# B's diagonal matrices built through a DRAM scratch by DMA, and z's gate applied with ScalarE's Silu

### What is the reference?

```python
xz = jnp.einsum('bld,ed->bel', hidden_states, W_in)
x, z = jnp.split(xz, 2, axis=1)
xc = jax.nn.silu(conv1d(x) + conv_b)                 # causal, 4 taps
x_dbl = jnp.einsum('bdl,ed->ble', xc, W_x)
dt, Bm, Cm = jnp.split(x_dbl, [DT_RANK, DT_RANK + D_STATE], axis=-1)
delta = jax.nn.softplus(jnp.einsum('blr,dr->bdl', dt, W_dt) + b_dt)
A = -jnp.exp(A_log)
def step(state, inp):
    d_t, b_t, c_t, u_t = inp
    dA = jnp.exp(d_t[..., None] * A)
    state = dA * state + (d_t * u_t)[..., None] * b_t[:, None, :]
    y_t = jnp.einsum('bdn,bn->bd', state, c_t)
    return (state, y_t)
y = scan(step) + D * xc
y = y * jax.nn.silu(z)
out = jnp.einsum('bdl,ed->ble', y, W_out) + b_out
```

### What was edited?

From the second group on the diagonal matrices are no longer computed by POOL. A scratch in DRAM (b_scr, 2 MB) is cleared once, from a zeroed buffer of h; then, in each group, eight DMAs write B's 8,192 values onto the diagonals (scatter: 64 partitions by 16 states each, four bytes apiece), and four DMAs load the matrices back, one quad of states each (diag_load, 512 KB). PE waits for these loads; the first group is still built by POOL.

For z, ACT copies the projection out of PSUM (Copy in place of Tanh), and a later Silu in place makes the gate: one z tile together with u's Silus at slot 12, and three at slot 20, in a visit of its own with two table loads. DVE's instruction for z and the scaling of w_out fall away. PE's z matmuls come one tile earlier in the order (z of the first tile of a group is made in the group before), and the ring of z has 6 buffers in place of 5. The buffer du moves into a part of the arena that is used only after the scan, which makes room for the longer ring.

```diff
...
-DA_RING, H_RING, DIAG_RING, U_RING, DELTA_RING, SZ_RING = 3, 5, 5, 6, 5, 5
+DA_RING, H_RING, DIAG_RING, U_RING, DELTA_RING, SZ_RING = 3, 5, 5, 6, 5, 6
+
+
+DIAG = QT * NS * SEQ
...
-        du = sb("du", [P, 2, GT])
+        du = hand.part["hv"].rearrange("p (r t) -> p r t", r=2)
...
-        PE_Z, ACT_Z, DVE_Z = (2, 14, 16, 18), (3, 15, 17, 19), (3, 15, 17, 19)
+        PE_Z, ACT_Z, ACT_Z_GATE = (2, 14, 16, 18), (3, 15, 17, 19), 20
...
+                sp.wait_ge(h_zero, 1)
+                for nq in range(4):
+                    sp.dma_start(b_scr[0:P * DIAG].rearrange("(p r f) -> r p f", r=4, f=DIAG // 4)[nq],
+                                 h[:, 0].rearrange("p b n t -> p (b n t)")).then_inc(cleared, 16)
+
+                def scatter(g):
+
+                    for b in range(2):
+                        lines = b_scr[b * SEQ * DIAG:b * SEQ * DIAG + SEQ * (DIAG + 1)].rearrange("(p f) -> p f", f=DIAG + 1)[:, 0:DIAG].rearrange(
+                            "p (q n t) -> p q n t", q=QT, t=SEQ)
+                        for tau in range(QT):
+                            sp.dma_start(lines[:, tau, :, 0], b_of[b * SEQ:(b + 1) * SEQ, tau, :], allow_slow_non_contiguous=True).then_inc(scattered, 16)
+
+                def diag_load(g, nq):
+                    at = 4 * g + nq
+                    gone, there = divmod(at - DIAG_RING, 4)
+
+                    sp.wait_ge(bu_ready, SLOTS * gone + 24 + 2 * there + 2)
+                    sp.dma_start(diag[:, at % DIAG_RING].rearrange("p q n t -> p q (n t)"),
+                                 b_scr[0:P * DIAG].rearrange("(p q n t) -> p q (n t)", q=QT, n=NS, t=SEQ)[:, :, nq * QN * SEQ:(nq + 1) * QN * SEQ]).then_inc(diag_in[nq], 16)
+
...
+                        if g:
+
+                            sp.wait_ge(xp_copied, 2 * g + 2)
+                            if g == 1:
+                                sp.wait_ge(cleared, 64)
+                            if g > 1:
+                                for nq in range(4):
+                                    sp.wait_ge(diag_in[nq], 16 * (g - 1))
+                            scatter(g)
                         sp.wait_ge(c_stored, 32 * g + 32)
                         for nq in range(2):
+                            if g:
+                                if nq == 0:
+                                    sp.wait_ge(scattered, 128 * g)
+                                diag_load(g, nq)
...
                         for nq in range(2, 4):
+                            if g:
+                                diag_load(g, nq)
...
-                        pe.wait_ge(diag_ready, 4 * j + nq + 1)
+                        if j:
+                            pe.wait_ge(diag_in[nq], 16 * j)
+                        else:
+                            pe.wait_ge(diag_ready, nq + 1)
...
-                def z_input(j, c, i):
-
-                    if c == 0 and i >= 0:
+                def z_input(k, at, i):
+
+                    if at == 0 and i >= 0:
                         pe.wait_ge(back_copied, 4 * i + 2)
-                    elif c == 1 and i >= 0:
+                    elif at == 1 and i >= 0:
                         pe.wait_ge(post_sum, 4 * i + 4)
-                    elif c:
-                        pe.wait_ge(zgated, 4 * j + c)
+                    elif k:
+                        pe.wait_ge(z_copied, k)
+                    else:
+                        pe.wait_ge(wwt_copied, 1)
+                    j, c = divmod(k, CI)
                     for tau in range(QT):
                         for kd in range(KD):
...
-                    if m in PE_Z:
-                        z_input(j, PE_Z.index(m), i)
...
-                    if j == 0:
-
-                        pe.wait_ge(wwt_copied, 1)
...
+                        if m in PE_Z and 0 <= CI * j + 1 + PE_Z.index(m) < CI * NG:
+                            z_input(CI * j + 1 + PE_Z.index(m), PE_Z.index(m), i)
...
-                    if m == ACT_U:
-                        if g:
-                            nc.scalar.preload_act_table_set("silu_and_others")
-                        for k in range(4 * g, 4 * g + CI):
-                            act.wait_ge(conv_done, k + 1)
-                            nc.scalar.activation(u[:, k % U_RING, :], u[:, k % U_RING, :], ACT.Silu).then_inc(u_ready, 1)
-                        nc.scalar.preload_act_table_set("exp_and_others")
...
 
-                            act.wait_ge(diag_ready, 4 * g)
+                            if g == 1:
+                                act.wait_ge(diag_ready, 4)
+                            else:
+                                act.wait_ge(scattered, 128 * (g - 1))
...
-                        nc.scalar.preload_act_table_set("exp_and_others")
+                        if m != ACT_Z_GATE:
+                            nc.scalar.preload_act_table_set("exp_and_others")
                     for c in (0, 1):
                         if m == ACT_DU[c]:
                             copy_du(4 * g + c, bank_p)
 
+                def silu(j, m):
+                    if m == ACT_U:
+                        ks, us = range(CI * j + 1, CI * j + 2), range(CI * (j + 1), min(CI * (j + 2), CI * NG))
+                    elif m == ACT_Z_GATE:
+                        ks, us = range(CI * j + 2, min(CI * j + 5, CI * NG)), ()
+                    else:
+                        return
+                    if j >= 0 or m == ACT_Z_GATE:
+                        nc.scalar.preload_act_table_set("silu_and_others")
+                    for k in ks:
+                        if k >= 0:
+                            act.wait_ge(z_copied, k + 1)
+                            nc.scalar.activation(sz[:, k % SZ_RING, :], sz[:, k % SZ_RING, :], ACT.Silu).then_inc(z_done, 1)
+                    for k in us:
+                        act.wait_ge(conv_done, k + 1)
+                        nc.scalar.activation(u[:, k % U_RING, :], u[:, k % U_RING, :], ACT.Silu).then_inc(u_ready, 1)
+                    nc.scalar.preload_act_table_set("exp_and_others")
+
                 def scan_piece(j, m, i):
-                    if m in ACT_Z:
-                        c = ACT_Z.index(m)
-                        k = 4 * j + c
+                    if m in ACT_Z and 0 <= CI * j + 1 + ACT_Z.index(m) < CI * NG:
+                        k = CI * j + 1 + ACT_Z.index(m)
                         act.wait_ge(z_ready, k + 1)
                         if k >= SZ_RING:
 
                             act.wait_ge(out_ready, 4 * ((k - SZ_RING) // CI) + 4)
-                        nc.scalar.activation(sz[:, k % SZ_RING, :], bank_q[:], ACT.Tanh, scale=0.5).then_inc(tz_ready, 1)
+                        nc.scalar.activation(sz[:, k % SZ_RING, :], bank_q[:], ACT.Copy).then_inc(z_copied, 1)
+                    if j < 0:
+                        return
                     for c, bank in ((2, bank_p), (3, bank_r)):
...
-                        if 0 <= j < NG:
-                            scan_piece(j, m, i)
+                        scan_piece(j, m, i)
...
+                        silu(j, m)
...
+                nc.gpsimd.memset(h[:, 0], 0.0).then_inc(h_zero, 1)
...
-                            if m == POOL_DIAG_OWN[3]:
+                            if j == 0 and m == POOL_DIAG_OWN[3]:
...
-                                if m == POOL_DIAG[nq]:
+                                if g == 0 and m == POOL_DIAG[nq]:
...
                     if s == 0:
 
                         dve.wait_ge(zero_ready, 1)
+                        dve.wait_ge(cleared, 64)
                     if half == 0:
...
-                    dve.wait_ge(zgated, k + 1)
+                    dve.wait_ge(z_done, k + 1)
                     nc.vector.tensor_tensor(sz[:, k % SZ_RING, :], y[:], sz[:, k % SZ_RING, :], ALU.mult).then_inc(gated, 1)
...
-
-                def scan_piece(j, m):
-                    if m in DVE_Z:
-                        c = DVE_Z.index(m)
-                        k = 4 * j + c
-                        dve.wait_ge(tz_ready, k + 1)
-                        nc.vector.scalar_tensor_tensor(sz[:, k % SZ_RING, :], sz[:, k % SZ_RING, :], 1.0, bank_q[:], ALU.add, ALU.mult).then_inc(zgated, 1)
...
-                            nc.vector.tensor_scalar(w_out[:], w_out[:], 0.5, None, ALU.mult)
...
-                        if 0 <= j < NG:
-                            scan_piece(j, m)
...
+    b_scr = dram("b_scr", (P * DIAG + SEQ,))
...
```

More of the change, by code:

```diff
@@ L161, in pe @@
                 else:
-                    pe.wait_ge(self.zgated, 4 * k + 4)
+                    pe.wait_ge(self.z_copied, min(4 * k + 5, 4 * NG))
                 nc.tensor.matmul(self.banks[i][:, 0:self.H], self.ones_bd[:], cut, start=True, stop=True)
@@ L264, in load_over_states, with mamba @@
         sp.dma_start(self.w_o, self.io["w_o"]).then_inc(self.out_in, 16)
-def mamba(nc, io, x_out, xT_out, c_scr, s_acc, w_dram, hand):
+def mamba(nc, io, x_out, xT_out, c_scr, b_scr, s_acc, w_dram, hand):
     with ExitStack() as ctx:
@@ L328, in mamba @@
```

(18 more changed lines are left out.)

### What did one profiled run look like?

How to read it: one execution, slowest core, us unless ns; L and a number is a source line. 1 busy time by engine, 2 the same in 40 slices (tenths; PEclk the granted TensorE clock), 3 DMA queues, 4 the chain that set the end, 5 groups by cost and what they waited for, 6 DMA issues and landing times. The chain is left out here.

```text
span 1057.8 us, 17427 instructions; the slowest of 8 cores (1053.2 to 1057.8 us)
## 1 busy us (share of the span) xinstructions
PE 933.5 (88%) x6894; PEld 729.5 (69%) x6896; DVE 859.3 (81%) x869; ACT 628.9 (59%) x990; POOL 835.9 (79%) x541
## 2 busy tenths in 40 slices
PE   4789999999999999999999999999988986988334
PEld 1567777877787778777877787777877775955212
DVE  3198998889889898989889898988877956667786
ACT  2857765686668665867586668567855511523224
POOL 0498899999999998999899989999999952031611
PEclk9899999999999999999999999999999996998557
DMA  6500170036002501340142015100620027100000
GB/s 148 140 21 1 36 195 2 1 102 180 1 12 76 155 1 31 100 111 1 42 121 80 1 42 157 43 21 2 190 65 11 1 87 219 41 1 1 1 1 20
DMA packets 39872, 65.11 MB, mean 62 GB/s; under 512 B 21616, under 2 KB 28528, under 8 KB 35056
## 3 DMA queue, kind: packets, MB, share of 16 engines
q1 hardware_dynamic: 39792, 64.01, 21.6%
HBM read 60.07 MB, written 3.93 MB: 61 GB/s over the span
## 5 line engine op out<-in xcount | busy, mean ns | idle before, releaser
L1007 POOL TENSOR_TENSOR m_h<-m_h,m_c_b 128x1024 f32<-128x1024 f32 x255 | 596.5, 2367 | 39.2 <-DVE m_h L1114 39.2
L1114 DVE TENSOR_TENSOR_SCAN m_h<-arena,m_bu 128x1024 f32<-128x1024 f32 x256 | 571.3, 2272 | 68.4 <-PE m_bu L493 59.8
L832 ACT ACTIVATE arena<-m_delta,m_a_neg 128x504 f32<-128x504 f32 x512 | 330.5, 706 | 56.3 <-DVE m_h L1114 56.1
L512 PE MATMUL m_y<-m_ident,m_h 128*128 128x128 f32 x2048 | 272.5, 276 | 11.9 <-POOL m_h L1017 10.3
L493 PE MATMUL m_bu<-arena,m_duT 64*128 64x256 f32 x2048 | 267.7, 395 | 17.0 <-DVE m_h L1114 16.7
L512 PEld LDWEIGHTS m_y<-m_ident,m_h 128*128 128x128 f32 x2048 | 227.8, 141 | 79.3 <-issue 71.5
L493 PEld LDWEIGHTS m_bu<-arena,m_duT 64*128 64x128 f32 x2048 | 184.6, 187 | 70.8 <-DVE m_h L1114 32.2
L1036 POOL TENSOR_TENSOR arena<-m_ident,m_xp 128x1024 f32<-128x1024 f32 x32 | 60.9, 1906 | 13.0 <-ACT m_xp L896 13.0
L566 PE MATMUL m_bank_q<-m_w_in,m_xg 128*128 128x128 f32 x512 | 62.6, 275 | 0.3 <-DVE m_sz L1143 0.3
L566 PEld LDWEIGHTS m_bank_q<-m_w_in,m_xg 128*128 128x128 f32 x512 | 59.7, 192 | 0.8 <-DVE m_sz L1143 0.5
L658 PE MATMUL m_bank_q<-m_w_out,m_sz 128*128 128x256 f32 x224 | 53.5, 382 | 0.0
(11 more groups left out here) (324 smaller groups left out, 1139.9 us busy)
## 6 DMA issues: line engine op xcount, KB each, us to landing
m_c_b<-c_scr SPq DMA_DIRECT2D x32, 1024.0 KB, 7.0
m_xg<-in_xT SPq DMA_DIRECT2D x32, 128.0 KB, 3.9
m_xtok<-in_x SPq DMA_DIRECT2D x8, 512.0 KB, 8.8
m_cg<-in_cT SPq DMA_DIRECT2D x8, 512.0 KB, 7.4
w_ternary<-m_tern_w SPq DMA_DIRECT2D x8, 256.0 KB, 4.2
t_w<-w_ternary SPq DMA_DIRECT2D x2, 1024.0 KB, 6.4
m_w_in<-in_w_in SPq DMA_DIRECT2D x2, 512.0 KB, 6.2
m_tern_w<-in_w_fc SPq DMA_DIRECT2D x4, 256.0 KB, 3.5
```

Source lines behind the costliest of these rows:

```text
L512: last = nc.tensor.matmul(tile_of(y[:], 2 * half + b), h[:, s % H_RING, b, n], ident[:], start=(m % 8 == 0 and n == 0 and b == 0), stop=(m ...
L832: nc.scalar.activation(dA[:, block_no % DA_RING, :, n, :, 1:], by_tile(delta[:, k % DELTA_RING, :])[:, :, :, 1:], ACT.Exp, scale=a_neg[:, ...
L1007: nc.gpsimd.tensor_tensor(h[:, s % H_RING], h[:, s % H_RING], c_b[:, nq].rearrange("p n (h b t) -> p h b n t", h=2, t=P)[:, half], ALU.mul ...
L1114: nc.vector.tensor_tensor_scan(h[:, s % H_RING].rearrange("p b n t -> p (b n t)"), dA[:, block_no % DA_RING, half * 2:half * 2 + 2].rearra ...
```

### How long did it take before?

| what | before |
|---|---|
| median of 3 runs | 1060.98 us (1060.31 to 1061.38) |
| the profiled execution's own time | 1059.78 us |
| its span, slowest core (5) | 1057.8 us (cores: 1053.2 to 1057.8) |
| busy: PE, DVE, ACT, POOL | 933.5, 859.3, 628.9, 835.9 us |
| POOL's product of the states with C (L1007) | x255, 2367 ns each |
| DVE's scan (L1114) | x256, 2272 ns each |
| ACT's decays (L832) | x512, 706 ns each |
| PE's sums over the states (L512) | x2048, 272.5 us busy |
| PE's bu matmuls (L493) | x2048, 267.7 us busy |
| load of C's rows (m_c_b) | 1024 KB each, 7.0 us from issue to landing |

### Did it help?

The edit cost 4.4% of the run time.

| | before | after |
|---|---|---|
| median | 1061.18 us (4 runs) | 1109.14 us (1104.36 to 1112.9, 4 runs) |
| ratio | | 1.0445, 95% interval 1.0409 to 1.0481 |
| profiled execution: span of the slowest core | 1057.8 us | 1110.4 us |
| start of the first scan | 48.01 us | 51.45 us |
| start of the last run of scans | 845.71 us | 904.71 us |

The change makes the kernel 4.5% slower, some 47 us. The scans run from 48.01 us to about 855 us in the kernel before.

A forecast was written before the change was run, and what follows sets the result against it. The prediction took PE and POOL to share the scan's limit, POOL alone in the last group. Gains of 10 and 2 us less costs of 1 and 3 us made -8 us: 1053 us, range 1040 to 1066.

The forecast's parts named there:

- The DMA path: Each group's scatter and load: eight transfers of 1,024 four-byte elements landing in about 13 slots, some 40 us; no row prices them.
- the sum: Whole kernel: -10 -2 +1 +3 = -8 us, giving 1053 us.
- 10 us on seven groups: Scan, seven groups: 1 to 2 us a group recovered by taking diagonal builds off POOL, 10 us.
- 2 us on the last: Last group: POOL sets the pace there, but only one build leaves it, 2 us gained.
- PE's gaps behind DVE: Scan: PE's waits of 0.26 and 0.42 us behind DVE's scan stay as they are.
- 1 to 2 us a group: Scan, each group: time recovered from PE's waits, including waits hidden between matmuls.
- one build for the last group: Last group: only one of POOL's diagonal builds, 1.9 us each, leaves it, worth 2 us.
- near 93%: Scan: POOL's busy share after losing about 7.6 us of builds a group, from 106.55 of 110 us.
- grow by 3 us: Prologue: ACT is on the chain there, so z's visit with two table loads costs about 3 us.
- the 1 us kept for PE's matmuls at slot 24: Scan: PE's delta matmuls at slot 24 follow ACT's slot 23, delayed by the slot 20 visit; 1 us loss.
- the 4 us that the prediction gave it: z's added work on ACT: losses of 1 us for the delta matmuls and 3 us in the prologue.
- The risk: DMA path: 20 us beyond the window in every group starves TensorE, about 1190 us; slower overall had chance 0.23.

### Why was the prediction wrong?

The main cause of the outcome, 4.5% slower, is the scatter of B onto the diagonals: 8,192 four-byte elements in each of seven groups. With the scatter taken out and everything else kept, the full 2 MB of loads a group included, the kernel is faster than before (ratio 0.9898, interval 0.9839 to 0.9957), against 1.0445 with it. Both of its sides count. Its traffic, with no load waiting for it, gives 1.0184, some 30 us over the kernel without a scatter; the wait for it in SP's order adds the other 28. The two fall differently. From POOL's norm step in one group to that in the next, a stretch takes 101.58 us without the scatter (mean of the 8 cores). The traffic alone makes the first such stretch 113.48 us, the second 103.77 and the fifth 101.63; with the wait they are 118.37, 108.54 and 108.41 us.

1. **The DMA path was left out of the sum; this is the step that failed.** The prediction asked only whether the eight transfers would land within 13 slots, some 40 us, and priced the case that they overrun that window by 20 us. They did not overrun it: the scatter went out at 347.2 us and its wait was over at 371.5 us, 24 us later. The window was the wrong measure. PE asked for the first matrix at 377.9 us, 31 us behind the scatter's start and not 40, and had to wait until 379.8, as the load behind the scatter takes 8.3 us more. And in SP's order the wait stands ahead of all that the next group needs. Counted from POOL's norm step in the group (at 333.04 us, in the kernel before at 302.94), the first load of C's rows goes out at 39.0 us where it went out at 31.7, and the first load of a diagonal at 38.4 us where it goes out at 15.4 with no scatter to wait for. They now start together, with x's and the context's loads behind them: 7.3 MB that take until about 404 us. The third diagonal load goes out only 2.7 us later than without the scatter (46.5 us behind the norm step against 43.8), but takes 20.3 us to land in place of 9.6, and PE waits 5.06 us for it. PE waits 7.7 us in all there, two of its blocks run at a lower clock behind such waits for 3.5 us more, and the stretch takes 113.06 in place of 101.96 us.

2. **No row priced a four-byte element, and the prediction took that as a tail, not as a term.** In the trace after, between 347 and 372 us, the queue ran 8,480 packets whose durations add up to 340 us (0.851 x 16 x 25 us), 40 ns each in the mean, for 32 KB. That is no fixed price, as the durations overlap and differ: where no load waits for the same eight transfers the queue's mean is 60 ns in one group (341 to 372 us, 9,284 packets, share 1.130) and 23 ns in another (231 to 262 us, 9,176 packets, share 0.432). What holds is the time: 24 us from the first issue to the end of the wait, of which the packets fill about 16 and the last 8 pass with the DMA engines all but idle. The page "DMA: Bandwidth & Descriptors" of the Trainium skill says in its "Rules for kernel authors" that a last dimension which is not contiguous lowers to one descriptor per element; by that rule the trace agrees, with 8,480 packets where eight transfers of 1,024 elements were issued.

3. **The loads' volume was not at fault alone.** With the scatter and its wait kept and loads of 32 KB in place of 512 KB the ratio is 1.0136, and the third to fifth stretches are 102.15, 101.59 and 103.13 us in the mean; with full loads and no scatter it is 0.9898. So the 2 MB cost nothing that shows where they can start when their buffers come free, and some 33 us where they must all start late; and the wait costs little in those stretches where little has to be loaded behind it.

4. **The order is not what saves it.** With C's rows 0 and 1 ahead of the wait and the four diagonal loads first behind it, the ratio is 1.0376. The diagonals' first load then still waits for the scatter's end: it goes out 38.8 us behind POOL's norm step, as in the changed kernel (38.4).

5. **The gain from POOL: the total was near by luck, its place was not.** The prediction put 10 us on seven groups and 2 us on the last, for what POOL gives up. With POOL's builds left out of the kernel before, and nothing in their place, it is 10 us less (ratio 0.9902, interval 0.9863 to 0.9941). But the full groups shrink from 101.96 to 101.65 us, since PE is busy 99.73 of them; the stretch that begins at slot 15 of the next to last group and ends at slot 15 of the last shrinks from 101.80 to 95.84 us. The reading that PE's gaps behind DVE stay was right (19.8 us of such waits over the scan with no scatter, 12.2 before); 1 to 2 us a group was too much. Counting one build for the last group was too little: that stretch holds four builds, at slots 21, 29, 31 and 1, 7.6 us of POOL's work, and before POOL was busy 98.38 us of it and PE only 94.67. The prediction also has POOL fall to near 93%; from its own rows 106.55 less 7.6 of 110 us is 90%, and without the builds POOL was at 89.8% (91.27 of 101.65 us). The sum did not use it.

6. **z's part was about right.** The prologue was to grow by 3 us: in the kernel with z's part alone the first scan starts at 51.40 us in place of 48.01, two table loads of 1.28 us and a Silu of 0.63 us standing before the first delta. The full groups stay 101.92 us apart, so the 1 us kept for PE's matmuls at slot 24 was not needed. Alone it measures 1.0011 (0.9983 to 1.0039): no change that is clear of noise, and the 4 us that the prediction gave it lie just inside the interval.

7. **The risk was named, with a price of 1190 us, but at a chance that kept it out of the range.** The end lay between the forecast and that case: the transfers stayed within the window, and the kernel lost 47 us all the same.

What stays open: the scatter's packets are nearly over by 363 us, the wait for it ends at 371.5, and no run separates these 8 us from the rest. No run shows either why the scatter's traffic alone costs 12 us in the first stretch and next to nothing from the third on. The stages behind the scan took 205.7 us in place of 212.1 in the profiled cores; the granted clock was higher there in one stretch (1.00 over 954.7 to 1004.7 us after, 0.95 over 906 to 956 us before), and no run was made for it.

### What carries over to other kernels?

Price a DMA by the number of its contiguous pieces before its bytes: 32 KB in four-byte pieces had packet durations of 340 us here and took 24 us to the end of the wait for them, where 4.19 MB in the kernel before had 221 us (43.1% of 16 engines over 32 us). When a wait is put into an in-order queue, list what stands behind it and when that used to start; a transfer that lands "in time" for its own reader can still push everything behind it onto the moment at which all of it is needed. Look at each group by itself: a mean over the scan would have hidden that the traffic alone costs only in the first ones. And before work is moved off an engine that is 97% busy, look whether the others are as full: seven microseconds a group taken from POOL gave 0.3 us while PE was at 98%.

### What did the runs show of the hardware?

After some waits PE's first block of matmuls ran at the lower of its two clock levels. Windows of the kernel after, on core 4 (us, PE busy, granted clock, DMA share, GB/s):

```profile
372.00:379.80 7.80, 5.88 (x70) 1.00 0.81 167
379.80:383.50 3.70, 3.67 (x17) 0.54 0.94 232
383.50:388.00 4.50, 4.50 (x29) 1.00 1.04 236
...
399.87:403.60 3.73, 3.73 (x17) 0.50 0.49 188
```

Sixteen bu matmuls take 2.00 us at 1.00 (2.4 GHz) and 3.68 to 3.78 us at 0.50 to 0.54 (1.2 GHz for nearly all of it); after the stretch the clock was back. It is not each wait, nor only the longer ones: behind one of 1.95 us it fell, and behind one of 3.57 us, at 494.51 us, the clock stayed at 1.00 and the block took 2.00 us. Where it falls, it adds 1.7 us to the wait, so the two costs are counted together in the 11.2 us above.
